# Flamingo gated cross-attention kernel: the probabilities' scratch store and loads are issued by ScalarE

## What was changed

The store of the probabilities and the four loads back, with their waits, move from SyncE's program into ScalarE's. In a step of ScalarE the store stands first, ahead of `o_high`, and the loads stand ahead of `q_part`. The semaphores' counts are shifted so that the first three steps, which have no cell to move yet, store and load zeros; the store's buffer is cleared for that.

```diff
--- before.py
+++ after.py
@@ -301,17 +301,6 @@
                 for k in range(4):
                     sp.dma_start(qk_T[k * 32:(k + 1) * 32, :, :], qk_dram[:, :, k, :].rearrange("i h n -> h i n")).then_inc(qk_in, 16)
 
-            def p_blocks_out(m):
-                sp.wait_ge(p_blocked, m * 64 + 192)
-                sp.wait_ge(p_in, m * 64 + 192)
-                sp.dma_start(p_dram.rearrange("g h j n -> (g h) j n"), p_blk[:, :, :]).then_inc(p_out, 16)
-
-            def p_turned_in(m):
-                sp.wait_ge(p_out, m * 16 + 64)
-                sp.wait_ge(pTlo_set, m * 16 + 64)
-                for k in range(4):
-                    sp.dma_start(p_T[k * 32:(k + 1) * 32, :, :], p_dram[:, :, k, :].rearrange("g h n -> h g n")).then_inc(p_in, 16)
-
             sp.dma_start(y[:, 0:CELLS, :], x_rows[:, 0:CELLS, :]).then_inc(y_next, 16)
             sp.dma_start(cst[:, :], consts).then_inc(s_cst, 16)
             for j in range(CELLS):
@@ -353,14 +342,11 @@
                 for s in range(STEPS):
                     i = it * STEPS + s
                     none = first and s == 0
-                    if not none:
-                        p_blocks_out(i - 3)
                     if last:
                         last_step_loads(s, 0)
                     else:
                         step_loads(it, s, 0)
                     if not none:
-                        p_turned_in(i - 3)
                         qk_blocks_out(i - 1, (s - 1) % 2)
                     if last:
                         last_step_loads(s, 1)
@@ -396,10 +382,8 @@
                 iteration(it)
             iteration(NIT - 1, last=True)
 
-            p_blocks_out(NCELL - 3)
             for k in range(2):
                 late_load(k)
-            p_turned_in(NCELL - 3)
             qk_blocks_out(NCELL - 1, (NCELL - 1) % 2)
             late_load(2)
             qk_turned_in(NCELL - 1)
@@ -408,15 +392,11 @@
 
             sp.wait_ge(ctx_t, NIT + CELLS)
             sp.dma_start(gw_all, gate_w[0:D, :].rearrange("d e -> (d e)").partition_broadcast(P)).then_inc(f_bias, 16)
-            p_blocks_out(NCELL - 2)
             sp.dma_start(gwl[:, :], gate_w[D:D + 1, :].rearrange("d e -> (d e)").partition_broadcast(P)).then_inc(f_bias, 16)
             sp.dma_start(gb[:, :], gate_b.partition_broadcast(P)).then_inc(f_bias, 16)
             sp.dma_start(b1_sb[:, :], b1).then_inc(f_bias, 16)
-            p_turned_in(NCELL - 2)
             for k in range(RING, RING + 3):
                 late_load(k)
-            p_blocks_out(NCELL - 1)
-            p_turned_in(NCELL - 1)
             for k in range(RING + 3, FLATE):
                 late_load(k)
             sp.wait_ge(qk_in, NCELL * 64 + 128)
@@ -514,8 +494,20 @@
                 nc.scalar.activation(oT_hi[:, :, :, :], ps_o[:, :].rearrange("p (b g s) -> p g b s", b=NB, g=GRP),
                                      ACT.Copy).then_inc(oThi_set, 1)
 
+
+            def p_blocks_out(m):
+                act_e.wait_ge(p_blocked, m * 64 + 256)
+                act_e.wait_ge(p_in, m * 64 + 256)
+                act_e.dma_start(p_dram.rearrange("g h j n -> (g h) j n"), p_blk[:, :, :]).then_inc(p_out, 16)
+
+            def p_turned_in(m):
+                act_e.wait_ge(p_out, m * 16 + 64)
+                act_e.wait_ge(pTlo_set, m * 16 + 64)
+                for k in range(4):
+                    act_e.dma_start(p_T[k * 32:(k + 1) * 32, :, :], p_dram[:, :, k, :].rearrange("g h n -> h g n")).then_inc(p_in, 16)
+
             def p_high(m):
-                act_e.wait_ge(p_in, m * 64 + 256)
+                act_e.wait_ge(p_in, m * 64 + 320)
                 nc.scalar.activation(pT_hi[:, :, :].rearrange("p b (g s) -> p b g s", g=GRP), turned_p, ACT.Copy).then_inc(pThi_set, 1)
 
             def kv_part(i, s):
@@ -552,12 +544,14 @@
             with act_e.Fori(0, NIT) as it:
                 for s in range(STEPS):
                     i = it * STEPS + s
+                    p_blocks_out(i - 3)
                     o_high(i - LAG)
 
                     if s % CELLS == 1:
                         act_e.wait_ge(y_done, i)
                     for ahead, j in SPLITS[s % CELLS][:2]:
                         high_piece(it * 2 + s // CELLS + ahead, j, (s // CELLS + ahead) % 2)
+                    p_turned_in(i - 3)
                     q_part(i)
                     for ahead, j in SPLITS[s % CELLS][2:]:
                         high_piece(it * 2 + s // CELLS + ahead, j, (s // CELLS + ahead) % 2)
@@ -572,22 +566,28 @@
                 act_e.wait_ge(ld[slot], landed + 16 * (k // RING + 1))
                 nc.scalar.activation(late_piece(w1_hi, w2_hi, k), raw[:, slot, :], ACT.Copy).then_inc(f_w_hi, 1)
 
+            p_blocks_out(NCELL - 3)
             o_high(NCELL - 4)
             act_e.wait_ge(ctx_lo, NIT + CELLS)
             late_high(0)
+            p_turned_in(NCELL - 3)
             softmax(NCELL - 2)
             p_high(NCELL - 3)
             for k in range(1, 3):
                 late_high(k)
             o_high(NCELL - 3)
+            p_blocks_out(NCELL - 2)
             late_high(3)
+            p_turned_in(NCELL - 2)
             softmax(NCELL - 1)
             p_high(NCELL - 2)
             for k in range(4, 6):
                 late_high(k)
             o_high(NCELL - 2)
+            p_blocks_out(NCELL - 1)
             for k in range(6, 9):
                 late_high(k)
+            p_turned_in(NCELL - 1)
             p_high(NCELL - 1)
             o_high(NCELL - 1)
             for k in range(9, FLATE):
@@ -746,12 +746,13 @@
             V.memset(as_fp32(pT_lo[:, :, :]).rearrange("p b r -> p (b r)"), 0.0).then_inc(pTlo_set, 16)
             V.memset(qk_T[:, :, :].rearrange("p i n -> p (i n)"), 0.0).then_inc(qk_in, 128)
             V.memset(p_T[:, :, :].rearrange("p g n -> p (g n)"), 0.0).then_inc(p_in, 64)
+            V.memset(p_blk[:, 2:4, :].rearrange("p j n -> p (j n)"), 0.0).then_inc(p_blocked, 64)
             V.memset(ssq[:, 2, :], 0.0).then_inc(q_set, 1)
             V.memset(ssk[:, 2, :], 0.0).then_inc(k_set, 1)
             V.memset(rsum[:, :], 1.0).then_inc(exp_set, 1)
             V.memset(rinv[:, :], 1.0).then_inc(qk_out, 32)
             V.memset(eps[:, :], RMS_EPS * HD)
-            V.memset(nmax[:, :], 0.0).then_inc(p_out, 16)
+            V.memset(nmax[:, :], 0.0)
             V.memset(ssk[:, 1, :], 1.0).then_inc(qk_blocked, 64)
             V.memset(hg[:, :, :], 0.0).then_inc(f_x2, 1)
             V.memset(half[:, :], -0.5).then_inc(s_init, 1)
```

## The program it belongs to

```python
def xattn(latents, context):                     # latents = layernorm(x)
    kv = jnp.concatenate([context, latents], axis=1)
    q = rms_norm((latents @ Wq) by heads, q_norm_w)
    k = rms_norm((kv @ Wk) by heads, k_norm_w)
    v = (kv @ Wv) by heads
    scores = jnp.einsum('bhgqd,bhkd->bhgqk', qg, k) * scale
    probs = jax.nn.softmax(scores, axis=-1)
    out = jnp.einsum('bhgqk,bhkd->bhgqd', probs, v)
    return out @ Wo

x = x + jnp.tanh(g_xattn[0]) * xattn(layernorm(x), ctx_4096)
x = x + jnp.tanh(g_ffn[0]) * ffn(layernorm(x))   # top 2 of 3 experts, 512 -> 512 -> 512
```

## Where the time went without the edit

| | before |
|---|---|
| time, median of 3 runs | 1685.84 us (1679.86 to 1686.0) |
| the profiled execution: time, span | 1684.35 us, 1682.6 us |
| mean granted TensorE clock | 0.986 of full speed |
| busy share: PE, DVE, POOL, ACT | 96%, 73%, 49%, 47% |
| DMA: the queue that SyncE issues to | 274288 packets, 283.11 MB, 56.1% of 16 engines' span |
| p store (256 KB), issue to landing, median | 2.1 us |
| p load (64 KB, four of them), issue to landing, median | 2.0 us |
| qk store (384 KB), qk load (96 KB, four of them) | 2.6 us, 2.4 us |
| share of the chain that ended last: PE, DMA, DVE, ACT, SyncE's queue | 74%, 10%, 6%, 3%, 3% |

### Profiler output for the unedited kernel

The page is one execution under the profiler, slowest core; times in us unless marked ns, Lnnn a source line. Parts: engine busy times, 40 slices in busy tenths (PEclk is TensorE's granted clock), DMA queues, the critical chain, the costliest instruction groups (busy, mean ns, idle before and its releaser), DMA issues.

```text
span 1682.6 us, 31924 instructions
## 1 busy us (share of the span) xinstructions
PE 1614.0 (96%) x9444; PEld 1422.7 (85%) x9444; DVE 1233.6 (73%) x2619; ACT 792.8 (47%) x2549; POOL 829.2 (49%) x750
## 2 busy tenths in 40 slices
PE   6999999999899999998999999999999967999998
PEld 5988888888798898887898888899888846888886
DVE  7767777777577777775777777777677758687786
ACT  4545555555455555554455555555555533222221
POOL 5556666655465666564556665665666640000000
PEclk9999999999899999999999999999999978999999
DMA  5676666666666666666666666676666651011000
GB/s 181 192 215 196 208 199 198 204 193 212 194 195 200 202 201 202 187 215 206 186 202 200 200 200 194 206 207 200 201 201 208 180 179 38 13 38 50 0 25 25
DMA packets 274371, 284.11 MB, mean 169 GB/s; under 512 B 28912, under 2 KB 194544, under 8 KB 274288
## 3 DMA queue, kind: packets, MB, share of 16 engines
q1 hardware_dynamic: 274288, 283.11, 56.1%
HBM read 192.29 MB, written 90.70 MB: 168 GB/s over the span
## 4 chain that ended last, share of the span: by engine, by line
PE 74%; DMA 10%; DVE 6%; ACT 3%; SPq 3%; issue 3%; POOL 2%; DVEq 0%; POOLq 0%; ACTq 0%
PE bank L989 17%; PE bank L990 17%; PE bank L991 17%; DMA p_scratch<-work 5%; PE bank L1043 5%; PE bank L1039 5%; PE bank L1040 5%; PE bank L1031 5%; DMA work<-p_scratch 3%; SPq L313 2%; DVE work L726 2%; ACT work L532 1%; DVE work L732 1%; ACT parts L519 1%; PE bank L996 1%
## 5 line engine op out<-in xcount | busy, mean ns | idle before, releaser
L989 PE MATMUL bank<-w_hi,kvt_hi 128*128 128x256 f32 (+1 forms) x1536 | 495.2, 322 | 0.0
L990 PE MATMUL bank<-w_lo,kvt_hi 128*128 128x256 f32 (+1 forms) x1536 | 492.4, 321 | 0.0
L991 PE MATMUL bank<-w_hi,kvt_lo 128*128 128x256 f32 (+1 forms) x1536 | 490.9, 320 | 0.0
L445 POOL TENSOR_TENSOR w_lo<-raw,w_hi 128x512 fp32r<-128x512 f32 x326 | 415.4, 1291 | 46.0 <-ACT w_hi L506 45.7
L991 PEld LDWEIGHTS bank<-w_hi,kvt_lo 128*128 128x128 f32 x1536 | 293.4, 191 | 21.6
L989 PEld LDWEIGHTS bank<-w_hi,kvt_hi 128*128 128x128 f32 x1536 | 293.9, 191 | 20.9
L990 PEld LDWEIGHTS bank<-w_lo,kvt_hi 128*128 128x128 f32 x1536 | 294.2, 192 | 19.5
L440 POOL TENSOR_TENSOR ssk<-ssk,half 128x2 f32<-128x2 f32 x128 | 89.3, 698 | 307.6 <-DVE ssk L699 307.6
L461 POOL TENSOR_TENSOR parts<-work,parts 128x512 fp32r<-128x512 f32 x131 | 169.6, 1295 | 128.7 <-ACT parts L519 128.3
L1039 PE MATMUL bank<-w_hi,parts 128*128 128x512 f32 x528 | 220.8, 418 | 1.4 <-ACT parts L514 1.4
L519 ACT ACTIVATE parts<-work 128x512 fp32r<-128x512 f32 x131 | 82.8, 632 | 274.7 <-DMA work<-p_scratch 274.7
(11 more groups left out here) (149 smaller groups left out, 3044.3 us busy)
## 6 DMA issues: line engine op xcount, KB each, us to landing
qk_scratch<-work SPq DMA_DIRECT2D x128, 384.0 KB, 2.6
work<-qk_scratch SPq DMA_DIRECT2D x512, 96.0 KB, 2.4
p_scratch<-work SPq DMA_DIRECT2D x130, 256.0 KB, 2.1
work<-p_scratch SPq DMA_DIRECT2D x520, 64.0 KB, 2.0
raw<-in_L_xattn_Wq SPq DMA_DIRECT2D x128, 256.0 KB, 3.2
raw<-in_L_xattn_Wo SPq DMA_DIRECT2D x128, 256.0 KB, 3.0
raw<-in_L_xattn_Wk SPq DMA_DIRECT2D x64, 128.0 KB, 2.6
raw<-in_L_xattn_Wv SPq DMA_DIRECT2D x64, 128.0 KB, 3.1
```

Of the source, the lines that this page charges most:

```text
L445: nc.gpsimd.tensor_tensor(w_piece(w_lo, par, j), raw[:, raw_slot(b, j), :], as_fp32(w_piece(w_hi, par, j)), ALU.subtract).then_inc(w_lo_se ...
L989: mm(out, a_hi_, b_hi_, start=k == 0, stop=False)
L990: mm(out, a_hi_, b_lo_, start=False, stop=False)
L991: last = mm(out, a_lo_, b_hi_, start=False, stop=k == n - 1)
```

## A guess before measuring

TensorE's step of about 10 us was taken as the bound, the probabilities' loop reaching about 10.2 us; 0.2 to 0.3 us for each of 128 steps, 25 to 40 us, less some 5 us, gave 1710 us, range 1655 to 1785 us.

## On the chip

The kernel now needs 12.4% more time.

| | before | after |
|---|---|---|
| time, median | 1685.49 us (1679.86 to 1686.0) | 1893.06 us (1887.91 to 1895.11) |
| ratio to before | | 1.1238, 95% interval 1.1219 to 1.1257 |
| span and mean granted clock of the profiled execution | 1682.6 us, 0.986 | 1886.1 us, 0.971 |

The change makes the kernel about 12% slower. Later comparisons ran on other chips, each beside the kernel before on the same chip (1678.88 and 1683.4 us); their ratios are the ones to compare. Where a time is called that of a single run, it has no interval.

What follows compares the result with a forecast made beforehand.

Steps and rivals of the forecast that it cites:

- `q_part` behind the loads: ScalarE's step: the loads' issue delays q_part and so VectorE's normalisation, 0.5 us a common step, another 1.5 us in two of eight.
- The loop as the thing to watch: Attention steps: the probabilities' loop, 9.3 us, is almost as long as TensorE's 10 us and would grow to about 10.2 us.
- The change takes none of these durations out of the loop: Probabilities' loop: its durations, such as 3.9 us from store's issue to loads' issue end, stay; only ScalarE's order is added.
- SyncE's earlier issues: SyncE's program: its earlier loads, together with the store's own queue, would give some 5 us back.
- The store's place behind `kv_part`: ScalarE's step: the store of the probabilities stands behind kv_part, costing up to 0.5 us more.
- The rival, late stores cured by a queue of their own: Store: lands in 2.1 us on its own queue, most of 29.4 us waits goes, about 1650 us; chance of faster 0.25.

## Review

### Why the prediction was wrong

**Main cause.** The change takes SyncE's waits and issues for the probabilities away from SyncE, and these had kept its bulk traffic out of the way of the four loads of the probabilities (the p loads). Free of them, SyncE issues the qk store, weights and qk loads (1108 KB on average) around and behind the issue of the p loads, and their way from the end of their issue to ScalarE's `p_high` grows from 1.67 to 3.61 us. The loop of the probabilities was almost as long as TensorE's step and now sets the time: one round goes from 10.34 to 11.89 us, 198 us over 128 steps of the 208 us measured. With SyncE made to wait in each step until the p loads were issued, they took 1.60 us again, still issued by ScalarE on its own queue; the kernel took 1831 us with only the qk store and what follows it held, and 1777 us with all of SyncE's step held. With the same hold opened beside the loads' issue instead of behind it, it took 2096 us. With the loads alone moved, and the store left with SyncE, it took 1906 us in a single run. The hold does not bring the whole loss back: 1777 us is 94 us over the kernel before, which the trace puts at two places told below, the p store's landing and `q_part` behind the loads.

**Direction: right.** Slower was forecast as the likeliest, at 0.58. It came out 12.4% slower, 1893 us for a forecast of 1710 us, and outside the range that ended at 1785 us. The direction came out for another reason than the one given: the forecast had the loads' place ahead of `q_part` as the cost, and in the change as made this was not what bound.

**The loop as the thing to watch: right.** The prediction put the probabilities' loop at 9.3 us in an undisturbed round beside about 10 us of TensorE's work, with little slack. There was less slack than that. Over all rounds the loop stood idle for only 0.35 us of the 10.34 us of a step, between the end of the exponentials and the normalisation, so its own work took about 10.0 us; one clean round was taken for the mean. Of the 2.04 us that the p loads' flight and issue gained, 1.55 us reached the end: about 0.28 us went into that idle time, and the store's part got 0.25 us shorter.

**"The change takes none of these durations out of the loop": the step that failed.** The durations were held fixed and only waiting in ScalarE's order was added. But the flight of a transfer is no constant of the transfer; it grew by 1.94 us a round because of what another engine issues beside it. The prediction booked SyncE's earlier issues as a gain of some 5 us. They are the loss: 1.94 us of flight in a round that got 1.55 us longer. In the timeline before, SyncE's qk store followed the last p load by 0.2 us (858.02 after 857.83, and the same on average): that was the sign that the loads' waits were also holding it.

**`q_part` behind the loads: right mechanism, but not what bound here.** Forecast were 0.5 us in a common round and 1.5 us more in two of eight. In the change as made, `q_part` did start 1.85 us after the first load's issue, but the normalisation stood only 0.07 us behind the exponentials, since the late loads delay these as well; and with `q_part` put ahead of the loads the kernel took 1901 us in a single run, no less than with the change as made. Where the loads were undisturbed, with all of SyncE's step held until ScalarE had done `q_part`, the gap before the normalisation was 0.73 us against 0.35 us before, 0.38 us a round or at most 49 us of the 94 us that this kernel was slower than before. No run removed it with the traffic still away, so its share of the time is read from the trace and not shown by a run. The store's place behind `kv_part`, forecast at up to 0.5 us more, cost nothing: it was issued 0.03 us after the last block was transposed, 0.06 us before the change.

**The rival, late stores cured by a queue of their own: it fell.** It held that stores were late behind bulk loads on the single queue, and gave 1650 us. Bulk transfers do delay the store, but a queue of its own does not free it of them. The store's part did shrink a little, from 2.36 to 2.11 us a round, some 32 us over the stage; by the trace less of SyncE's traffic was in flight when the store was issued, 71 KB instead of 289 KB on average. With the store alone moved to ScalarE's queue 559 KB were in flight then, it landed after 3.19 us, its part grew to 3.23 us, and the kernel took 1754 us. In the change as made the store landed after 2.06 us in the 103 rounds with nothing of SyncE's in flight or issued beside it.

The Trainium skill says in "DMA: Bandwidth & Descriptors", section "Issuing engines are not separate DMA queues", that DMAs started by different engines end up on the same 16 DMA engines and interleave there, and that issuing from several saves only the time of the issue. The traces agree: ScalarE's queue (q10) and SyncE's (q1) together moved 283.6 MB where q1 alone had moved 283.1 MB, and the p loads on q10 took 3.45 to 4.50 us in every kernel that had a megabyte of q1 issued beside them. Here the time saved on SyncE was harmful, as SyncE used it to issue its bulk earlier.

**Left open.** How the loss of each round divides between the qk store, the weights and the qk loads was not tried one by one. With all of SyncE's step held (1777 us), 0.38 us a round is the store's part, which stays longer than before (2.74 to 2.36 us). The trace shows 461 KB in flight when the store is issued, 289 KB before, 2.7 of the four qk loads among them, which fits; no run took them away with the rest unchanged. How much of the 62 us that the reordering on SyncE's queue alone cost (the p store behind the step's first weight piece, the qk store ahead of the p loads: 1745 us in a single run) belongs to either of its two moves was not tried either. By the trace the p store landed only 0.13 us later, and the p loads were issued 0.50 us later behind its landing.

### What to carry to other kernels

Waits and issues on a DMA-issuing engine are also an order of traffic: before moving a latency-bound transfer to another engine, list what the first engine would issue in the freed time and whether it lands beside that transfer. Where a transfer sits on the loop that sets the time, let bulk transfers wait until it is issued (or has landed), and check by the time from its issue to its user, not by the issue cost saved. Take the slack of a loop from the idle time between its links over many rounds: here it was 0.35 us a round, where one clean round beside a step of about 10 us suggested twice that.

### What the hardware showed that I had not expected

- The issue of a DMA costs ScalarE what it costs SyncE: the p store 0.349 against 0.338 us, a p load 0.456 against 0.431 us (medians). Four loads hold ScalarE for 1.87 us, and `q_part` behind them starts 1.85 us after the first one's issue, where it started 0.40 us after it before.
- A queue of its own does not keep a transfer free of the other queue's traffic. The p store landed 2.06 us after its issue with nothing of SyncE's in flight or issued beside it, 2.72 us with 461 KB in flight when it was issued, and 3.15 to 3.19 us with 536 to 559 KB, all on the other queue.
- The loads flew 1.64 us where a 384 KB store on their own queue was issued 0.71 us ahead of them and landed by about the end of their issue, and 3.45 to 4.50 us where over 1 MB was issued on the other queue around and behind them. These kernels differ in amount and time as well as in queue, so this does not tell which queue is worse. The DMA engines were busy for 0.78 of the time, at 222 GB/s, from the first load's issue to `p_high` in the change as made, and for 0.29, at 84 GB/s, with all of SyncE's step held (means of all rounds).

The windows view of the change as made, over part of one round's loads, a round with much beside them, and then of the kernel with all of SyncE's step held (DMA share and GB/s are the last two columns):

```profile
861.80:866.50 4.70, 4.70 (x35) 4.33 (x33) 1.68 (x4) 0.60 (x1) 2.16 (x2) 1.00 0.96 270
```

```profile
852.50:856.80 4.30, 4.30 (x27) 3.79 (x26) 1.95 (x4) 0.64 (x2) 3.05 (x3) 1.00 0.45 143
```

0.96 of the engines' time and 270 GB/s with the bulk beside the loads, 0.45 and 143 GB/s with the bulk held until 855.07.
